# Two message-passing layers over 100,000 edges: radial products of the first layer zero-padded to 128 rows and moved ahead of the head products, with both gathers of a chunk issued together

### What does this kernel compute?

```python
s_n, v_n = equiv_layernorm(s, v, gamma_s, beta_s, gamma_v)
msg_s = (s_n @ Ws_src)[src] + (s_n @ Ws_dst)[dst]              # gathers of 160-wide rows
msg_v = (v_n x Wv_src)[src] + (v_n x Wv_dst)[dst]
w1 = rbf @ W_rbf                                               # radial products: 16 -> 224 per edge
m1_s, m1_v = cg_tp(msg_s, msg_v, y0, y1, *split(w1))           # products of msg, w1 and y
a = sum(leaky_relu(m1_s @ W_alpha) * alpha_dot, -1)            # logits, 4 heads
val_s, val_v = m1_s @ Ws_val, m1_v x Wv_val
val_v = val_v * sigmoid(val_s @ Wg);  val_s = sigmoid(val_s)
m2_s, m2_v = cg_tp(val_s, val_v, y0, y1, w2...)
h = concat(m2_s @ Ws_vlin, m2_v x Wv_vlin)                     # head products
out = node + segment_sum(softmax_by_dst(a) * h, dst) @ Wp
```

### What was edited?

The radial products take 16 rows of the stationary operand before. Now `rbf` and `w_rbf` have 128 rows, of which rows 16 to 127 are zeroed once at the start by two memsets on GpSimd; the loads of `w_rbf` move behind these memsets, and the loads of `rbf` still fill rows 0 to 15. In TensorE's `stage0` the radial products leave the head of the step, where they were made for chunk t+1, and stand between the transposes `t1` and the head products `hm`, for chunk t+2. On GpSimd the two gathers of destination rows of a chunk follow its two gathers of source rows directly, three chunks ahead; before, they were issued one step later, after a wait for the source rows to land.

```diff
--- before.py
+++ after.py
@@ -177,7 +177,7 @@
         ident = sb("ident", [P, P])
         iota = sb("iota", [P, P])
         nodecon = sb("nodecon", [P, NT, 2])
-        w_rbf = sb("w_rbf", [16, 224])
+        w_rbf = sb("w_rbf", [P, 224])
         w_ms0 = sb("w_ms0", [P, ES])
         w_mv0 = sb("w_mv0", [P, 2, P])
         w_hs0 = sb("w_hs0", [P, S])
@@ -248,7 +248,7 @@
         brk = sb("brk", [P, NC + 1])
         loc1 = sb("loc1", [P, 2, 2 * Q1])
         idx = sb("idx", [P, 2, 4 * Q], I32)
-        rbf = sb("rbf", [16, 2, Q, G, P])
+        rbf = sb("rbf", [P, 2, Q, G, P])
         y1 = sb("y1", [P, 2, 2 * Q1 * 4])
 
         M = sb("M", [P, 2, G, MW])
@@ -488,10 +488,6 @@
             load(e0s[:, :], a["Wps"])
             load(n1s[:, 0:96], a["sc_ws"])
             load(n1s[:, 96:160], a["lin1_ws"])
-            load(w_rbf[:, 0:32], a["W_rbf"][:, 128:160])
-            load(w_rbf[:, 32:96], a["W_rbf"][:, 0:64])
-            load(w_rbf[:, 96:160], a["W_rbf"][:, 64:128])
-            load(w_rbf[:, 160:224], a["W_rbf"][:, 160:224])
             for h in range(2):
                 rs = slice(64 * h, 64 * h + 64)
                 load(w_edge1[rs, 0:64], a["fc_w2"][:, 0:64])
@@ -499,7 +495,11 @@
                 load(w_edge1[rs, 96:160], a["fc_w2"][:, 64:128])
                 load(w_edge1[rs, 160:224], a["fc_w2"][:, 160:224])
 
-            sp.wait_ge(s_zero, 8)
+            sp.wait_ge(s_zero, 10)
+            load(w_rbf[0:16, 0:32], a["W_rbf"][:, 128:160])
+            load(w_rbf[0:16, 32:96], a["W_rbf"][:, 0:64])
+            load(w_rbf[0:16, 96:160], a["W_rbf"][:, 64:128])
+            load(w_rbf[0:16, 160:224], a["W_rbf"][:, 160:224])
             load(w_fi[0:64, 0, 0:96], a["lin2_ws"][0:64, :])
             load(w_fi[64:128, 0, 96:128], a["lin2_wv"][0:64, :])
             for h in range(2):
@@ -558,7 +558,7 @@
                     return
                 if v.sup_past(2):
                     sp.wait_ge(LA["w"], v.num - Q)
-                sp.dma_start(rbf[:, v.sslot].rearrange("f q g p -> f (q g p)"),
+                sp.dma_start(rbf[0:16, v.sslot].rearrange("f q g p -> f (q g p)"),
                              a["rbf_line"][:, bass.ds(v.data(), 1), :].rearrange("f a e -> f (a e)"))\
                     .then_inc(LA["rb"][v.sslot], 16)
 
@@ -689,7 +689,7 @@
         def _(pool):
             nc.gpsimd.memset(zeros, 0.0).then_inc(s_zt, 1)
             for t in (gam_v[:, :], n0v[:, :], e0v[:, :], n1v[:, :], w_fi[:, :, :], fc1[:, :], w_mv0[:, :, :],
-                      w_hv0[:, :, :]):
+                      w_hv0[:, :, :], w_rbf[:, :], rbf[:, :, :, :, :]):
                 nc.gpsimd.memset(t, 0.0).then_inc(s_zero, 1)
 
             def wait(sem, count):
@@ -706,26 +706,14 @@
                     wait(LA["m"], v.num - 3)
                 if v.place == 0:
                     wait(LA["ix"][v.sslot], v.sup_round(16))
-                for g in range(G):
-                    c = 2 * v.place + g
-                    pool.indirect_dma_start(gat0[:, v.slot8, g, :], None, src_tab.ap(),
-                                            bass.IndirectOffsetOnAxis(ap=idx[:, v.sslot, c:c + 1], axis=0))\
-                        .then_inc(LA["ga"][v.slot8], 16)
-
-            def gather_dst0(v, total):
-
-                if not inside(v, total):
-                    return
-                wait(LA["ga"][v.slot8], v.slot_round(64, 8) - 32)
-                for g in range(G):
-                    c = 2 * Q + 2 * v.place + g
-                    pool.indirect_dma_start(gatd[:, v.slot8, g, :], None, dst_tab.ap(),
-                                            bass.IndirectOffsetOnAxis(ap=idx[:, v.sslot, c:c + 1], axis=0))\
-                        .then_inc(LA["ga"][v.slot8], 16)
+                for c, gat, table in ((2 * v.place, gat0, src_tab), (2 * Q + 2 * v.place, gatd, dst_tab)):
+                    for g in range(G):
+                        pool.indirect_dma_start(gat[:, v.slot8, g, :], None, table.ap(),
+                                                bass.IndirectOffsetOnAxis(ap=idx[:, v.sslot, c + g:c + g + 1], axis=0))\
+                            .then_inc(LA["ga"][v.slot8], 16)
 
             def pool0(t, total):
                 gather0(t + 3, total)
-                gather_dst0(t + 2, total)
             loop_steps(pool, Q, NS, False, 3, 0, pool0)
 
             pool.wait_ge(s_flag, 1)
@@ -887,12 +875,12 @@
                 ins.then_inc(LA["h"], 1)
 
             def stage0(t, total):
-                factors0(t + 1, total)
                 e1(t + -1, total)
                 t2(t + -2, total)
                 t1(t, total)
+                factors0(t + 2, total)
                 hm(t + -2, total)
-            loop_steps(pe, Q, NS, False, 1, 2, stage0)
+            loop_steps(pe, Q, NS, False, 2, 2, stage0)
 
             pe.wait_ge(s_flag, 1)
             general = pe.value_load(flag[0:1, 0:1], min_val=0, max_val=EP)
```

### What does the profiler show before the change?

How to read it: one execution, slowest core, us unless ns; L and a number is a source line. 1 busy time by engine, 2 the same in 40 slices (tenths; PEclk the granted TensorE clock), 3 DMA queues, 4 the chain that set the end, 5 groups by cost and what they waited for, 6 DMA issues and landing times. The chain is left out here.

```text
span 4081.4 us, 97513 instructions
## 1 busy us (share of the span) xinstructions
PE 3634.0 (89%) x21340; PEld 2698.3 (66%) x21340; DVE 3625.3 (89%) x12933; ACT 3012.1 (74%) x11120; POOL 2564.8 (63%) x2464
## 2 busy tenths in 40 slices
PE   3799999999999999999999976975799999999997
PEld 2588888888888888888888865873433333333335
DVE  6599999999999999999999997876699999999995
ACT  0488888888888888888888865751377778777775
POOL 0576776777777776777777731110377777777772
PEclk9999999999999999999999998995699999999999
DMA  5333333333333333333333327980233333333334
GB/s 158 94 89 89 87 89 88 88 89 87 89 89 87 89 87 88 89 87 89 87 89 88 87 59 217 273 243 11 64 93 95 94 94 95 94 95 93 97 93 115
DMA packets 299254, 410.95 MB, mean 101 GB/s; under 512 B 98197, under 2 KB 234389, under 8 KB 298933
## 3 DMA queue, kind: packets, MB, share of 16 engines
q0 software_dynamic: 127008, 208.99, 22.3%
q1 hardware_dynamic: 172180, 201.26, 15.2%
HBM read 309.09 MB, written 100.94 MB: 100 GB/s over the span
## 5 line engine op out<-in xcount | busy, mean ns | idle before, releaser
L711 POOL DMA_INDIRECT ACC<-src_tab,idx x784 | 785.7, 1002 | 498.7 <-issue 219.7
L786 POOL DMA_INDIRECT ACC<-hid_tab,idx x784 | 810.7, 1034 | 414.6 <-issue 239.4
L722 POOL DMA_INDIRECT SC<-dst_tab,idx x784 | 874.3, 1115 | 238.9 <-issue 232.8
L1051 ACT ACTIVATE MT<-TR 128x768 f32<-128x768 f32 x784 | 593.4, 810 | 5.9 <-PE TR L836 5.9
L1040 ACT ACTIVATE ACC<-W,ACC 128x64 f32<-128x64 f32 x2352 | 587.5, 347 | 0.0
L836 PE MATMUL TR<-ident,M 128*128 128x128 f32 x4704 | 579.5, 273 | 6.3 <-DVE M L1396 6.0
L836 PEld LDWEIGHTS TR<-ident,M 128*128 128x128 f32 x4704 | 527.9, 141 | 7.3 <-DVE M L1396 6.9
L885 PE MATMUL HP<-w_hv,MT 128*128 128x128 f32 x3136 | 520.0, 288 | 0.0
L860 PE MATMUL E<-w_mv,MT 128*128 128x128 f32 x3136 | 478.0, 275 | 0.0
L860 PEld LDWEIGHTS E<-w_mv,MT 128*128 128x128 f32 x3136 | 438.0, 192 | 0.0
L828 PE MATMUL W<-w_rbf,rbf 16*128 16x224 f32 x1568 | 402.8, 376 | 20.3 <-DMA rbf<-in_rbf_line 18.1
(11 more groups left out here) (244 smaller groups left out, 7947.9 us busy)
## 6 DMA issues: line engine op xcount, KB each, us to landing
h_tab<-ACC SPq DMA_DIRECT2D x392, 160.0 KB, 1.8
SC<-h_tab SPq DMA_DIRECT2D x50, 640.0 KB, 5.0
TAB<-h_tab SPq DMA_DIRECT2D x48, 640.0 KB, 5.2
ACC<-in_e64T SPq DMA_DIRECT2D x98, 256.0 KB
ACC<-src_tab,idx POOLq DMA_INDIRECT x784
SC<-dst_tab,idx POOLq DMA_INDIRECT x784
ACC<-hid_tab,idx POOLq DMA_INDIRECT x784, 3.5
agg_tab<-ACC POOLq DMA_DIRECT2D x49, 240.0 KB, 4.1
```

Source lines behind the costliest of these rows:

```text
L711: pool.indirect_dma_start(gat0[:, v.slot8, g, :], None, src_tab.ap(), bass.IndirectOffsetOnAxis(ap=idx[:, v.sslot, c:c + 1], axis=0))\
L722: pool.indirect_dma_start(gatd[:, v.slot8, g, :], None, dst_tab.ap(), bass.IndirectOffsetOnAxis(ap=idx[:, v.sslot, c:c + 1], axis=0))\
L786: pool.indirect_dma_start(gat1[:, v.slot8, g, :], None, hid_tab.ap(), bass.IndirectOffsetOnAxis(ap=idx[:, v.sslot, c:c + 1], axis=0))\
L1051: nc.scalar.activation(dst[:, 0:3].rearrange("p k g e -> p (k g e)"), tr[:, 0:3 * G, :].rearrange("p a e -> p (a e)"), ACT.Copy).then_inc( ...
```

### What were the times without the change?

| | |
|---|---|
| time, median of 3 runs | 4085.38 us (4083.24 to 4085.74) |
| the profiled execution | 4083.02 us, span 4081.4 us |
| TensorE matmul (PE) busy | 3634.0 us, 89% of the span |
| VectorE (DVE) busy | 3625.3 us, 89% |
| ScalarE (ACT) busy | 3012.1 us, 74% |
| GpSimd (POOL) busy | 2564.8 us, 63% |
| granted TensorE clock, mean of the span | 0.968 |

### What did the forecast say?

The prediction took a TensorE-ScalarE loop through W to bound the first edge layer at 5.77 us a chunk, and VectorE alone afterwards. Forecast: 4085 - 106 (VectorE's wait) + 2 (memsets) = 3981 us, range 3955 to 4015.

### What happened to the run time?

Change in run time: -3.3%.

| | before | after |
|---|---|---|
| time, median | 4085.31 us (4080.99 to 4087.67, 8 runs) | 3951.32 us (3946.74 to 3954.56, 8 runs) |
| the profiled execution | 4083.02 us, span 4081.4 us | 3961.58 us, span 3959.9 us |
| ratio | | 0.9672, 95% interval 0.9662 to 0.9683 |

The kernel is 134 us faster.

What follows compares the result with a forecast made beforehand.

Steps and rivals of the forecast that it cites:

- the loop that the prediction named: First edge layer: TensorE's head products, W, then E; ScalarE's weigh0, squash and copy after W, before the next head products.
- W out of the loop: TensorE, first layer: W between transposes and head products fills the wait for the copy, which no longer depends on W.
- 128 rows shorten TensorE's stream: TensorE per chunk: W's 224 columns take 0.77 us, E's 168 take 0.29 us; stream falls from 5.50 to about 5.2 us.
- Of VectorE's wait of 0.35 us, 0.27 go, the rest being loop turns: VectorE's L1407, mostly waiting for E: 0.27 us less in each of 392 chunks, 106 us in all.
- Then VectorE alone binds: First layer after the change: with TensorE's stream at about 5.2 us a chunk, VectorE alone is the limit.
- GpSimd is busy 63% of the span, so asking for both tables at once costs nothing: GpSimd's gathers of source and destination rows: issuing both together adds no time.
- Two memsets cost about 2 us: Start of the kernel, before the constants' loads: two more memsets, at 0.74 us for 768 columns, add about 2 us.
- The loop of transposes, W, head products and VectorE's products that might have closed at 5.85 us: First layer, head products now behind W: strongest way to slower, 4116 us if it closed; slower given 0.04.

### Why the prediction had the loop right and the size wrong

The main cause is the loop that the prediction named. Before, the head products waited for ScalarE's copy, ScalarE for the radial products W, and W for the head products before it, while VectorE waited for the edge products E behind W. The change takes W out of this loop, the three waits fall to zero, and a chunk of the first layer goes from 5.791 to 5.473 us: 124 us over the layer, of 134 us in all. The forecast had 104 us: 106 from the chunk, less 2 for memsets. That VectorE had slack before is shown directly: 0.20 us more VectorE work per chunk left the kernel before at 4084 us.

- **"W out of the loop" and "128 rows shorten TensorE's stream": both right and both needed, the second for another reason.** With the new place alone the kernel took 3988 us, with 128 rows alone 3996 us, with both and the gathers as before 3949 us. The rows alone shorten the loop without opening it. The place alone does not run into TensorE's own stream, which the prediction put at 5.50 us: TensorE, shown busy 493.5 of 500 us, still waited for VectorE, and its stream without that wait is about 5.28 us (an estimate from the starts). It runs into a second loop, of transposes, W, head products and VectorE's products behind them, at 5.56 us a chunk, in which VectorE starts on the head products 0.15 us later than in the kernel after. W on 128 rows measured 0.76 us (forecast 0.77), the first pair of E behind it 0.29 us (forecast 0.29). By the starts, 16 rows cost a chunk 0.38 us in all, and only at the two changes: the step between W's middle records is 0.189 us on 16 rows and on 128, while the last record ahead of W and W's first took 0.19 us more, and W's last and the first behind it 0.19 us more. The Trainium skill, TensorEngine Tiling (Array Packing), section Key Properties, says that a change of tiling mode drains TensorE. A cost at the changes alone would fit that; no run here shows whether 16 rows are a mode of their own.
- **"Of VectorE's wait of 0.35 us, 0.27 go, the rest being loop turns": the term that was mis-sized.** The chunk lost 0.318 us, which makes 124 us in place of 106. Nothing stayed for loop turns: VectorE's waits for E are 0.6 us in all 392 chunks. And the wait itself was larger than the idle time showed: with VectorE's stream at 5.32 us a chunk (5.525 us fully busy with an extra 0.20 us) and a chunk of 5.791 us it was 0.47 us, because overlapping records hide short holds; by the starts 0.44 us of it were the wait for E. That the forecast missed by no more is partly luck: 0.47 us opened up, and the gather issues took 0.15 us of them back.
- **"Then VectorE alone binds": wrong.** VectorE waits for gathered rows as well. An extra 0.20 us of VectorE work per chunk cost the kernel after 25 us, where 78 would have shown an engine that alone sets the pace. With half of the gather issues taken off GpSimd (fixed rows, loaded by SyncE's queue, in place of the destination rows) the kernel took 3893 us, the chunk VectorE's 5.32 us, and only there did the same extra work show in full, at 82 us.
- **"GpSimd is busy 63% of the span, so asking for both tables at once costs nothing": right in its result, wrong in its reason.** The gathers alone changed nothing that can be measured (ratio 0.9994, 0.9984 to 1.0004). But a share over the whole span said nothing on this stage. In it a chunk needs four issues, in the trace after 4.23 us busy and 1.22 us between them; that fills the whole chunk, and GpSimd falls from three chunks ahead to one. The trace before had it already: 346 issues in 500 us, 366.1 us busy and at least 0.30 us before each, are about 5.44 us a chunk (an estimate from these numbers), close to where the chunk stopped, and the sum left it out. So 0.15 us of each chunk, about 59 us, that the opened loop would have given were held back by the number of gather issues; their order did not matter (5.453 us with the gathers as before).
- **"Two memsets cost about 2 us": the length was right, 2.1 us, the cost was nothing.** They hid behind the 59.2 us for which TensorE waits for constants anyway. The layer started 4.1 us earlier in the trace; with both tables asked for at once alone it started 2.7 us earlier.
- **The loop of transposes, W, head products and VectorE's products that might have closed at 5.85 us** did not close in the kernel after: VectorE takes 0.27 us ahead of its first use of the head products, as where nothing is waited for. With W there on 16 rows it did close, at 5.56 us.

What stays open: of the 0.15 us, 0.09 lie ahead of the addition of the gathered rows, which starts 1.66 us (median) after the chunk's last gather issue ends, against 5.64 us before. Most of the rest is VectorE itself held for 0.03 to 0.05 us at a time where a gather issue starts with one of its instructions: from L1376 to the next start it takes 0.18 us where an issue starts within 0.02 us of L1376, and 0.13 us elsewhere. Why is open. How long the issues would be without VectorE's work beside them was not measured, and the fixed rows that stood in for the destination rows came by another queue. The 5.6 us of the 134 us that lie neither in the chunks nor in the start of the layer are of the size of the spread between executions.

### What carries over to other kernels?

When several engines are each shown over 90% busy and each waits once per round, look for the loop that ties them, and move out of it the step that depends on nothing in it; taking a cost off the loop and moving it out are worth less together than their sum (here 133 us against 86 and 93), because the next limit takes over. To find it, add up each engine's work per round in this stage, with the gaps between its instructions, GpSimd's gather issues included; a busy share of the whole span tells nothing of that, and an engine that is shown 98% busy can still be waiting. The distance between starts, and a small extra operation on one engine, measure its true slack better than the idle time in the trace.

### What did the runs show of the hardware?

The length of a gather issue is not fixed: 0.94 us at its shortest, but often longer, and the long ones end at the same places of VectorE's stream: of 393 that took over 1.0 us between 500 and 2200 us, 328 end just ahead of the start of L1439 or L1467. From GpSimd's timeline after:

```profile
1304.40 1.10 POOL L711 DMA_INDIRECT SC<-dst_tab,idx  x1 [0.30 <-issue]
1305.81 1.18 POOL L711 DMA_INDIRECT SC<-dst_tab,idx  x1 [0.30 <-issue]
...
1326.88 1.81 POOL L711 DMA_INDIRECT SC<-dst_tab,idx  x1 [0.30 <-issue]
```

and from VectorE's:

```profile
1305.55 0.28 DVE L1439 TENSOR_TENSOR fX<-V,ACC 128x128 f32<-128x128 f32 x1
...
1307.03 0.35 DVE L1467 TENSOR_TENSOR ACC<-HP,tG 128x192 f32<-128x192 f32 x1
```

The first two end at 1305.50 and 1306.99 us, each 0.04 to 0.05 us before one of these two starts. That VectorE's work stretches the issues is shown by one run: one more VectorE multiplication per chunk in the kernel before, with the chunk and the gathers unchanged, took the issues for destination rows from 1.126 to 1.237 us. With half of the issues gone, the issues that were left took 1.34 us on average. The Trainium skill, SBUF — State Buffer, section SBUF: two separate sides, says that GpSimd and VectorE share a pair of ports as an exclusive lock: an operation of VectorE with two inputs in SBUF and an operation of GpSimd that reads SBUF block each other, and the one that starts first holds the ports for its whole instruction. Issues and VectorE instructions that lengthen each other would fit that; no run here shows that it is these ports.
